# Reordering the work before attention: small loads first, interleaved transposes, an earlier weight split and a fifth norm group

**Trace summary.** How to read it: one execution, slowest core, us unless ns; L and a number is a source line. 1 busy time by engine, 2 the same in 40 slices (tenths; PEclk the granted TensorE clock), 3 DMA queues, 4 the chain that set the end, 5 groups by cost and what they waited for, 6 DMA issues and landing times.

```text
span 1051.4 us, 35814 instructions
## 1 busy us (share of the span) xinstructions
PE 893.3 (85%) x12455; PEld 832.7 (79%) x12456; DVE 708.5 (67%) x1793; ACT 623.3 (59%) x1405; POOL 483.5 (46%) x370
## 2 busy tenths in 40 slices
PE   3869999999994497899999999999999998787770
PEld 2757888787894386799989999998998997776760
DVE  1457777777576899666676666767667667776761
ACT  0366666566522210677776777767677777776760
POOL 3011111111000000687767868777776885554662
PEclk7869999999995555899999999999999998998985
DMA  9300000000031210656564554646455447777756
GB/s 238 78 1 2 0 0 0 0 0 0 15 99 52 85 65 5 181 104 145 116 153 78 119 111 70 151 80 163 73 119 135 92 87 186 198 192 188 185 128 217
DMA packets 55127, 102.76 MB, mean 98 GB/s; under 512 B 9584, under 2 KB 33719, under 8 KB 54716
## 3 DMA queue, kind: packets, MB, share of 16 engines
q0 software_dynamic: 30912, 37.57, 21.4%
q1 hardware_dynamic: 22972, 63.99, 19.5%
q10 hardware_dynamic: 1216, 0.84, 0.2%
HBM read 79.17 MB, written 23.20 MB: 97 GB/s over the span
## 4 chain that ended last, share of the span: by engine, by line
PE 41%; DVE 4%; issue 4%; ACT 3%; DMA 2%; DVEq 2%; ACTq 1%; SPq 1%; POOL 0%; POOLq 0%
PE hps L1122 20%; PE ops L1131 19%; ACT w2h L1165 3%; PE xps L1106 3%; DMA w1lb<-b1s_d 1%; DVE w2l L1221 1%; DVE part L1241 1%; DMA ysum<-yb_d 1%; DVE hidl L1233 1%; DVEq L1006 1%; DVEq L1011 1%; ACT hid L1175 1%; ACTq L1011 0%; DVE w1l L1221 0%; DVEq L1241 0%
## 5 line engine op out<-in xcount | busy, mean ns | idle before, releaser
L1122 PE MATMUL hps<-xT,w1h 128*128 128x128 f16 x1836 | 257.3, 222 | 34.5 <-DMA w1lb<-b1s_d 21.3
L1131 PE MATMUL ops<-w2h,hidh 128*128 128x192 f16 x924 | 230.5, 249 | 11.0 <-DVE part L1241 11.0
L1058 POOL DMA_INDIRECT xg<-xrow_d,get_at x162 | 166.3, 1027 | 157.7 <-DVE get_at L1261 103.9
L1174 ACT ACTIVATE hidh<-hps 128x384 f16<-128x384 f32 x306 | 151.0, 493 | 135.8 <-PE ops L1131 118.3
L1131 PE MATMUL ops<-w2l,hidh 128*128 128x192 f16 x924 | 229.8, 249 | 0.0
L1131 PE MATMUL ops<-w2h,hidl 128*128 128x192 f16 x924 | 229.5, 248 | 0.0
L1233 DVE TENSOR_TENSOR hidl<-hid,hidh 128x384 f16<-128x384 f32 x306 | 170.2, 556 | 80.4 <-ACT hid L1175 60.7
L1122 PE MATMUL hps<-xT,w1lb 66*128 66x128 f16 x918 | 205.7, 224 | 0.0
L1122 PE MATMUL hps<-xT,w1hr 128*128 128x128 f16 x918 | 203.7, 222 | 0.0
L1122 PE MATMUL hps<-xT,w1l 128*128 128x128 f16 x918 | 203.2, 221 | 0.0
L1122 PEld LDWEIGHTS hps<-xT,w1h 128*128 128x128 f16 x1836 | 151.6, 100 | 44.0 <-issue 25.7
(11 more groups left out here) (204 smaller groups left out, 1873.1 us busy)
## 6 DMA issues: line engine op xcount, KB each, us to landing
raw<-in_W SPq DMA_DIRECT2D x33, 576.0 KB
raw<-in_W SPq DMA_DIRECT2D x33, 384.0 KB
raw1r<-in_W SPq DMA_DIRECT2D x66, 192.0 KB
arena<-in_xpT SPq DMA_DIRECT2D x9, 384.0 KB, 22.4
xg<-xrow_d,get_at POOLq DMA_INDIRECT x162
xrow_d<-xrow SPq DMA_DIRECT2D x1, 2176.0 KB, 7.0
ya_d<-h SPq DMA_DIRECT2D x1, 1632.0 KB, 5.3
yb_d<-xn SPq DMA_DIRECT2D x1, 1632.0 KB, 5.9
```

The source lines that it names most:

```text
L1058: pool.indirect_dma_start(xg[:, XROW * r:XROW * r + XROW], None, d["xrow"][:, :], bass.IndirectOffsetOnAxis(ap=get_at[:, r:r + 1], axis=0) ...
L1122: mm = nc.tensor.matmul(o, w, x, start=(k == 0), stop=(k == len(terms) - 1))
L1131: mm = nc.tensor.matmul(ops[:, 0:D], a[i][:, col], w[par][:, wcol], start=(i == 0 and c == 0 and a is hidh and w is w2h), stop=(i == 1 and ...
L1174: nc.scalar.activation(hidh[i][:, :], hps[i][:, 0:HALF], ACT.Gelu, scale=1.0 / WSCALE)
```

**Starting point.**

| what | value |
|---|---|
| median of 3 runs | 1052.04 us |
| profiled execution | 1053.18 us, span 1051.4 us |
| TensorE matmul busy | 893.3 us (85%) |
| VectorE, ScalarE, GpSimd busy | 708.5, 623.3, 483.5 us |
| TensorE busy from 7 to 22 us, and granted clock | 4.35 us, 0.77 |
| the same from 22 to 32 us | 10.00 us, 0.50 |
| the same from 32 to 50 us | 17.38 us, 1.00 |
| the same from 50 to 64 us | 5.11 us, 0.59 |
| DMA share 7 to 22, 22 to 32, 32 to 50 us | 0.98, 1.03, 0.22 |
| ScalarE high split of the Q and K weights | 51.19 to 54.05 us |
| GpSimd's first `columns` starts | 62.85 us |
| first projection starts | 63.87 us |

**Task.**

```
h = patches(x) @ proj_w.T + proj_b + pos_emb        # 32 images, 36 patches of 768 features, 192 wide
h = concat([h, one_hot(x_txt) @ word_table], axis=1) # and 32 words of each: 32 x 68 rows of 192
h = h + attention(layernorm(h))                      # 12 heads of 64, f32
h = h + mixture_of_experts(layernorm(h))             # 4 groups of 8 experts, 192 -> 768 -> 192
```

**Change tried.** The loads of `pos`, the patch bias and `where` are issued before the patch weights, and TensorE waits for them before tile 0 and no longer inside it. The last norm group (tiles 4 to 8) is made two: 4 to 6 and 7 to 8. TensorE forms tiles 0 to 6, transposes the first group of words, forms tile 7, transposes the second group of words, forms tile 8, and transposes the patch groups. On ScalarE the copies of patch tiles are taken in smaller portions, so that the third root stands behind tile 4's copy instead of tile 8's, and the high split of the Q and K weights stands ahead of the copies of tiles 5 to 8. VectorE's list has the fifth group behind the fourth; its low split of the Q and K weights still stands between the third group's low halves and the fourth group's normalisation.

```diff
@@ -152,7 +152,7 @@
 
         block = ctx.enter_context(nc.Block())
 
-        LN_ORDER = ((IMG_TILES, IMG_TILES + 4), (IMG_TILES + 4, NT), (0, 4), (4, IMG_TILES))
+        LN_ORDER = ((IMG_TILES, IMG_TILES + 4), (IMG_TILES + 4, NT), (0, 4), (4, 7), (7, IMG_TILES))
         TG = [(t, min(2, t1 - t)) for t0, t1 in LN_ORDER for t in range(t0, t1, 2)]
         LN_GROUPS = [[g for g, (t, _) in enumerate(TG) if t0 <= t < t1] for t0, t1 in LN_ORDER]
         NORMED = [sum(n for _, n in TG[0:g + 1]) for g in range(len(TG))]
@@ -162,13 +162,12 @@
         @block.sync
         def _(sp):
             sp.dma_start(ids[:, :], io["idsT"][:, :]).then_inc(s_idin, 16)
+            sp.dma_start(pos[0:S_IMG, :], io["L0_tok_pos_emb"][:, :]).then_inc(s_pos, 16)
+            sp.dma_start(pos[S_IMG:S_IMG + 1, :], io["L0_tok_proj_b"].unsqueeze(0)).then_inc(s_pos, 16)
+            sp.dma_start(where[:, :], io["where"][:, :]).then_inc(s_pos, 16)
             sp.dma_start(pw[:, :, :], io["pwT"][:, :, :]).then_inc(s_pw, 16)
             for t in range(IMG_TILES):
                 sp.dma_start(xp[:, t], io["xpT"][t]).then_inc(s_patch[t], 16)
-                if t == 0:
-                    sp.dma_start(where[:, :], io["where"][:, :]).then_inc(s_pos, 16)
-                    sp.dma_start(pos[0:S_IMG, :], io["L0_tok_pos_emb"][:, :]).then_inc(s_pos, 16)
-                    sp.dma_start(pos[S_IMG:S_IMG + 1, :], io["L0_tok_proj_b"].unsqueeze(0)).then_inc(s_pos, 16)
             sp.dma_start(ident16[:, :], io["ident16"][:, :]).then_inc(s_id16, 16)
             for k, cols in enumerate((QK_COLS, V_COLS)):
                 sp.dma_start(wqkv[:, cols], io["wqkv"][0:P, cols]).then_inc(s_w[k], 16)
@@ -206,28 +205,39 @@
 
         @block.tensor
         def _(pe):
-            pe.wait_ge(s_pw, 16)
-            for t in range(IMG_TILES):
+            def embed(t):
                 pe.wait_ge(s_patch[t], 16)
                 if t >= len(pbank):
                     pe.wait_ge(s_emb, t - len(pbank) + 1)
                 out = pbank[t % len(pbank)][:, 0:D]
                 for k in range(KF):
                     nc.tensor.matmul(out, xp[:, t, k, :], pw[:, k, :], start=(k == 0), stop=False)
-                if t == 0:
-                    pe.wait_ge(s_pos, 48)
                 nc.tensor.matmul(out, where[:, P * t:P * t + P], pos[:, :], start=False, stop=True).then_inc(s_pe, 1)
+
+            def transpose_rows(k):
+                for g in LN_GROUPS[k]:
+                    t0, n = TG[g]
+                    pe.wait_ge(s_x16, g + 1)
+                    if g >= 2:
+                        pe.wait_ge(s_tev, g - 1)
+                    for j in range(n):
+                        for c in range(3):
+                            o = P * (n * c + j)
+                            tr = nc.tensor.transpose(tbank[g % 2][:, o:o + P], x16[:, t0 + j, P * c:P * c + P],
+                                                     ident16[:, :])
+                    tr.then_inc(s_tp, 1)
+
+            pe.wait_ge(s_pw, 16)
+            pe.wait_ge(s_pos, 48)
+            for t in range(7):
+                embed(t)
             pe.wait_ge(s_id16, 16)
-            for g, (t0, n) in enumerate(TG):
-                pe.wait_ge(s_x16, g + 1)
-                if g >= 2:
-                    pe.wait_ge(s_tev, g - 1)
-                for j in range(n):
-                    for c in range(3):
-                        o = P * (n * c + j)
-                        tr = nc.tensor.transpose(tbank[g % 2][:, o:o + P], x16[:, t0 + j, P * c:P * c + P],
-                                                 ident16[:, :])
-                tr.then_inc(s_tp, 1)
+            transpose_rows(0)
+            embed(7)
+            transpose_rows(1)
+            embed(8)
+            for k in range(2, len(LN_ORDER)):
+                transpose_rows(k)
             pe.wait_ge(s_wl, 2)
             pe.wait_ge(s_pad, 3)
 
@@ -343,22 +353,28 @@
                     nc.scalar.mul(dst[:, cols], src[:, cols], WSCALE).then_inc(s_wh, 1)
 
             act.wait_ge(s_pad, 1)
-            copy_patches(0, 4)
+            copy_patches(0, 3)
             take_root(nc, act, 0, LN_ORDER, mv, eps, rstd, s_var, s_std)
             high_halves(0)
-            copy_patches(4, 6)
+            copy_patches(3, 4)
             take_root(nc, act, 1, LN_ORDER, mv, eps, rstd, s_var, s_std)
             high_halves(1)
-            copy_patches(6, IMG_TILES)
+            copy_patches(4, 5)
             take_root(nc, act, 2, LN_ORDER, mv, eps, rstd, s_var, s_std)
             high_halves(2)
             split_high(0, QK_COLS)
+            copy_patches(5, 7)
             copy_columns(0)
+            copy_patches(7, 8)
+            copy_columns(1)
             take_root(nc, act, 3, LN_ORDER, mv, eps, rstd, s_var, s_std)
-            copy_columns(1)
             high_halves(3)
+            copy_patches(8, IMG_TILES)
             copy_columns(2)
+            take_root(nc, act, 4, LN_ORDER, mv, eps, rstd, s_var, s_std)
             copy_columns(3)
+            high_halves(4)
+            copy_columns(4)
             split_high(1, V_COLS)
 
             def copy_qk(k):
```

**Forecast.** The prediction took the relay of engines up to the last ScalarE copy, where attention starts at 62.8 us, as the bound. One shift summed: 1052.0 + 1.1 = 1053.1 us; it predicted 1053.0 us, range 1050.3 to 1055.5.

**Effect.** Run time stayed within half a per cent, up by 0.32%.

The kernel after takes 1054.48 us (median of 22 runs, 1050.44 to 1059.82) against 1051.2 us of the kernel before timed beside it (22 runs, 1046.19 to 1055.7): a ratio of 1.0032 with a 95% interval of 1.0016 to 1.0048, so slower by some 3.3 us. The profiled execution took 1052.1 us, near the fast end of the 22, with a span of 1050.3 us. It is 1.1 us shorter than the span shown for before, so this pair of traces alone would tell the wrong story.

What follows compares the result with a forecast made beforehand.

Steps and rivals of the forecast that it cites:

- 1.1 us for a later start of attention: Head before attention: the last ScalarE copy was to end near 63.9 us instead of 62.8, giving 1052.0 + 1.1.
- The narrow position table holds back what is issued behind it; moved ahead of the patch weights, it delays them and tile 0.: Loads at kernel start: the 37-row, 166 KB table holds one DMA engine; tile 0's products fall behind 21 us.
- The slow clock ends 10.7 us after dense work starts, so tile 6 ends near 45 us.: TensorE's patch tiles: tile 2 was to end near 34 us and tile 6 near 45, about 1.6 us later.
- The third root moves forward by some 6 us, and ScalarE's weight split then holds back the copies of tiles 5 and 6 and with them VectorE.: ScalarE and VectorE before attention: root from 48.85 to about 43 us, split from 51.2 to 46, copies at 49.
- The last copy ends 1.1 us later than now.: End of the head on ScalarE: tile 8 copied only at 57 us, then about 6.5 us more, ending near 63.9.
- Everything behind 63 us is untouched, so only a shift of that point counts.: From attention's start to the kernel's end: no change expected except a shift of the last copy's end at 62.8 us.

Runs made afterwards that it cites:

- second trace: The kernel before run once more, unchanged, for another trace and as the null of the timing: 1050.4 us (10 runs), ratio 0.9999.
- third trace of the kernel after: The kernel after, unchanged, traced again when timed beside its form with the sparse TensorE stretches made dense: 1054.64 us (12 runs).

**Why the prediction was right in its range and wrong in its reason.**

The prediction was 1053.0 us in a range of 1050.3 to 1055.5, most likely within 0.3% of before. The measured 1054.48 us lies in the range, on the slow side, a little outside that 0.3% (ratio 1.0032, interval 1.0016 to 1.0048), where the prediction had put a chance of 0.16. The hit is in part luck: the sum had one term, 1.1 us for a later start of attention, and that was not there, while the 3.3 us that were measured lie where the prediction looked for nothing.

The main cause of the measured loss, as the traces show it, is the granted clock in the projection behind attention, at about 280 to 310 us, in code that the change does not touch. The same 306 products took 29.6 us in each of three traces of the kernel before and 32.8 to 33.7 us in each of four of the kernel after (in both, one trace is of the kernel without its experts stage). In the latter the clock fell twice to 1.2 GHz, for 3.4 us each time (longer in one of them), at half speed a loss of 1.7 us each, together 3.4. With TensorE's two sparse stretches there made dense (fillers in a wait, and the 36-column router products spread among projections) the projection was back at 29.6 us and the kernel at 1051.59 us, 3.05 us less than the kernel after timed beside it at 1054.64 us. So the traces put the loss in these stretches, and it goes when they are made dense.

That the medians differ for this reason alone is not shown. The same two measures took 2.3 us off the kernel before (1051.56 beside 1053.89 us, ratio 0.9982, interval 0.996 to 1.0004), whose traces have no fall there to remove. The mean granted clock that is recorded for each execution suggests why. Of 83 executions of the kernel before that were timed beside the experiments, 19 had 0.893 to 0.895 and took 1054.7 to 1056.6 us; the other 64 had at least 0.896 and a median of 1050.9 us. With the sparse stretches made dense, none of 12 executions of it was below 0.896 or took more than 1053.0 us. Against the first trace of before (0.897, span 1051.4 us), 0.894 is by estimate 7 us more at half clock (2 x 0.106 x 1054.5 = 224 us against 2 x 0.103 x 1051.4 = 217), and two falls of 3.4 us would be that. So the kernel before may well have the same two falls in some of its executions, and the kernel after in most of its own (4 of 44 reached 0.908, the value of its two traces with the stretches made dense); no trace of such an execution of before exists.

Point by point:

- *The narrow position table holds back what is issued behind it; moved ahead of the patch weights, it delays them and tile 0.* Right in effect. The patch weights landed 15.0 us after their issue instead of 4.4 (15.0 to 16.5 us in four traces), and tile 0 started at 20.5 to 21.4 us instead of 6.4 to 7.0. With the load order alone changed it started at 22.7. Table, positions and bias were only moved together, so which of the three holds the rest back was not separated. By the Trainium skill, "DMA: Bandwidth & Descriptors", section "Why a DMA increments its semaphore by 16 and not by 1", a transfer uses the largest number of engines up to 16 that divides its outer size, which for a table of 37 rows is one engine. The delay of 10.6 us agrees with that; that it was a single engine no row here shows.
- *The slow clock ends 10.7 us after dense work starts, so tile 6 ends near 45 us.* Wrong. In the traces of after TensorE needed 3.5 to 5 us from its first product to full speed in three of four, where tile 6 ended at 41.0 to 42.2 us, and 9 us in one, where it ended at 44.3. The 10.7 us came from a single execution of the kernel before, in which the clock had fallen to 0.50 during the wait inside tile 0 and rose at 32.1 us; in its second trace it rose near 26.2 us. The Trainium skill, "TensorE: Matmul & The Clock Gate", section "What's actually happening", says that what watches the activity is free-running and does not start anew with the kernel, so that the transition moves from run to run; these traces agree in that. The page gives half a microsecond either way for it, and here it moved by 5 us.
- *The third root moves forward by some 6 us, and ScalarE's weight split then holds back the copies of tiles 5 and 6 and with them VectorE.* Right in kind. The root moved from 48.85 to 39.14 us in the first pair of traces (45.6 to 48.9 us in three of before, 39.1 to 42.5 in four of after), and VectorE waited 3.85 us for the copies. From the root to the end of the last copy it then took 19.9 to 20.3 us instead of 13.9.
- *The last copy ends 1.1 us later than now.* Wrong in size and sign. It ended at 59.2, 60.3, 59.7 and 62.8 us in the four traces of after (mean 60.5) and at 62.8, 60.1 and 59.6 in three of before (mean 60.8). The head was worth nearly nothing: the root is some 6.4 us earlier in the mean, and the way from it to the last copy, which holds the wait for the split and a group more, is 6.1 us longer. The baseline of the sum, 62.8 us, was itself the latest of three.
- *Everything behind 63 us is untouched, so only a shift of that point counts.* This is the step that failed. The code there is untouched, its clock was not. The part behind the projection did stay put: from the last router list product to the end it took 634.2 to 637.7 us in the nine traces of full kernels, with no order between before (634.2 to 636.6) and after (634.6 to 637.7).

Which part of the change brings it: with the load order alone the kernel took 1055.44 us beside 1052.83 of before (ratio 1.0025, 0.9999 to 1.0051), with the same two falls of the clock in the projection and attention started at 64.3 us, against 60.6 to 63.9 in the traces of before. Its one trace and its median say that the load order suffices for the loss, but the interval just includes none. The new order of norm groups and copies can then only win back what the late tile 0 costs; it was not run alone.

What stays open is why the falls came in the projection in each of the five traces with a late tile 0 and the sparse stretches as they were, 260 us behind it, and in none of the three with an early one. The sparse stretches are the same and equally long in both (3.5 us of transposes and router products); what differs is where in time they lie. That this is what decides fits the traces but was only argued.

**What to carry to other kernels.**

Read a stage's clock from several traces before putting a price on it: one execution of the kernel before showed a half-clock stretch of 17 us in the head that the next did not, and one pair of traces had the slower kernel 1.1 us ahead. Compare also the mean clocks of the executions that were not traced. A change that shifts TensorE's start can come with half-clock stretches in code it does not touch; look for places where dense products follow a wait or a run of narrow products, and spread the narrow ones among dense ones. A small load can hold up a big one that is issued behind it: here three small ones, the largest a table of 37 rows, moved the landing of the patch weights by 10.6 us.

**What the hardware showed that was not expected.**

In the third trace of the kernel after the clock fell at 306.6 us although TensorE's records show it busy without a gap from 303.0 to 306.6 us; what it did there was eight f32 transposes and sixteen 36-column products. The Trainium skill, "TensorE: Matmul & The Clock Gate", section "Why this matters for your kernels", warns of idle gaps between bursts of products, and of loops over few rows that wait for a DMA; here the fall followed narrow products without a gap. In the five traces with a late tile 0 and the sparse stretches as they were it came 0 to 1.0 us behind them each time. With the router products spread among the projections it came in neither of two traces with a late tile 0. But the narrow products alone do not bring it: in three traces of the kernel before they took the same 3.5 us, and no fall came.
